# An attention and mixture-of-experts kernel: three lists of blocks in place of two, tables and gathers further ahead

## Chip, cores and metric

One core of a Trainium2 chip. The time is the device time of one execution in microseconds (us). The profile was taken of one execution.

## What is computed

The reference takes x (2 x 1024 tokens of width 256) through one layer of cross-attention and one layer of experts:

```python
x = x + attention(layernorm(x), ctx)        # 16 heads of 16, 77 keys, rope on q, head norms, softmax
xf = layernorm(x)                           # 2048 tokens
scores = softmax(xf @ gate_w)               # 8 experts, the two best kept, their weights normalised
h = gelu(xf @ w1[e] + b1[e])                # 256 -> 1024
y = h @ w2[e] + b2[e]                       # 1024 -> 256
out = x + sum over the two experts of weight * y
```

All arithmetic on the path is float32.

## The kernel before

**Attention, in pairs.** The 2048 tokens are 8 pairs (PAIRS) of two tiles of 128 rows. Every engine has its own program, a hand-written order of steps, and waits on semaphores. Step i of each engine works on pair i and on its neighbours: DVE turns the scores of pair i, adds the attention output to x for pair i-1 (`residual`), normalises it (`rows2`, the tile xn2), and routes pair i-2 (`route`, 17 small parts). SyncE (SP) stores both of these to DRAM (`rows_store`: acc_rows and xn2_rows).

**Routing.** `route` gives each of the 256 tokens of a pair two slots, one for each chosen expert, in `slot_table` (8 experts with room for 2048 entries each, 8 bytes an entry: token and weight). GpSimd (POOL) writes them with four indirect DMAs of 128 entries (`scatter`, L316). The counts of each expert run on from pair to pair.

**Blocks.** The expert layer works on 39 blocks (BLOCKS) of 128 slots of one expert. A list of blocks, `meta`, says for each block its expert and its first slot; `block_list` on DVE works it out from the counts. There are two lists: the first holds 9 blocks (EARLY), all of which are full once the pairs 0 to 3 are routed, the second the other 30, after the last pair.

**One block n** passes through these steps. SP: `table_load` (L259) brings the 128 entries to `table` (1 KB) and waits for them; `w1_load` (L255) brings the expert's w1 (1 MB) to one of three places of `w1b`. w2 of all experts stays in SBUF. POOL: `gather` (L367, L370) copies the token numbers to `gidx` and gathers 128 rows of xn2_rows to `xg`. PE: `xg_turn` (L691) transposes the rows, DVE's `turned` (L1218) copies them to `xgTs`, `up` (L707) multiplies by w1, ScalarE's `gelu` (L502) writes `hTs`, `down` (L721) multiplies by w2, DVE's `result` (L1226 to L1234) adds the bias and scales, and POOL's `add_back` (L377) adds the rows to acc_rows. A last DMA copies acc_rows to the output.

**Order around the change.** PE runs `up(n+1)`, `xg_turn(n+2)`, `down(n)` for each block. One buffer `xg` and one `gidx` serve all blocks, so that gather n can't be issued before `xg_turn(n-1)` is done. SP takes table n+3 and then, once `up(n)` is done, w1 of block n+3. The routing of the last two pairs is set among the first six blocks (UNROLLED), which are written out; the rest are loops. `slots` and `entry` have one buffer each, so that the routing of a pair waits at L1047 for the scatters of the pair before. SP's order between the parts is:

```python
for t in range(EARLY_PAIRS + 1):
    rows_store(t)
sp.wait_ge(s["meta_ready"], 1)
for n in range(W1_RING):
    w1_load(n, n)
sp.wait_ge(s["scattered"], 64 * EARLY_PAIRS)
for n in range(W1_RING):
    table_load(n)
rows_store(PAIRS - 3)
```

Of the kernel before, what the change touches and what calls it, by code (L numbers as in the profile page):

```python
# [7 lines left out]
I32 = mybir.dt.int32  # L8
# [28 lines left out]
EARLY_PAIRS = 4  # L37
EARLY = 4 * EARLY_PAIRS - (EXPERTS - 1)
UNROLLED = 6

BLOCK_STEPS = 2
W1_RING = 3

# [15 lines left out]
def xattn_moe_kernel(nc, x, ctx_in, wqT, q_b, wkvT, kv_b, qn_w, qn_b, kn_w, kn_b, woT, out_b,  # L59
# [8 lines left out]
    with ExitStack() as ctx:  # L68
# [3 lines left out]
        def sem(name):  # L72
# [32 lines left out]
                for b in range(BATCH)]  # L105
# [31 lines left out]
        slots = sb("slots", [P, 2, 2], I32)  # L137
        entry = sb("entry", [P, 2, 2, 2], I32)
        nblki = sb("nblki", [1, 2, EXPERTS], I32)
        taken = sb("taken", [1, EXPERTS])  # L140
# [8 lines left out]
        gidx, sidx = sb("gidx", [P, 1], I32), sb("sidx", [P, 1], I32)  # L149
        hTs = sb("hTs", [P, W1_RING, KF, P])  # L150
        xg, xgTs = sb("xg", [P, D]), sb("xgTs", [P, KD, P])
# [7 lines left out]
            pv_done o_ready oT_done oTs_ready a_done x1_ready xn2_ready xn2_stored  # L159
            acc_stored xn2_late acc_late late_filled xn2T_done xn2Ts_ready logits_done lsub_ready gexp_done mask_ready rank_done  # L160
            slots_ready pos_ready x_next padded scattered  meta_steps list_steps meta_ready
            table_in idx_ready gathered xgT_done xgTs_ready hT_done
# [4 lines left out]
                                       for n in ("s_done", "low_ready", "exp_done"))  # L167
        v_in = [sem(f"v_in{b}") for b in range(BATCH)]
# [4 lines left out]
        def rank_bank():  # L173
            return tail_bank[:, 2 * EXPERTS:4 * EXPERTS]

# [16 lines left out]
        def _(sp):  # L192
# [36 lines left out]
            sp.dma_start(xn2_rows[TOKENS:ROWS, :], on[:, 0, :]).then_inc(s["xn2_stored"], 16)  # L229
            sp.dma_start(acc_rows[TOKENS:ROWS, :], on[:, 0, :]).then_inc(s["acc_stored"], 16)  # L230
# [6 lines left out]
            sp.dma_start(xn2_rows[2 * P * EARLY_PAIRS:TOKENS, :],  # L237
                         x.rearrange("b s d -> (b s) d")[2 * P * EARLY_PAIRS:TOKENS, :]).then_inc(s["late_filled"], 16)

            def rows_store(t):  # L240
                kept = "stored" if t < EARLY_PAIRS else "late"
                if t == EARLY_PAIRS:
                    sp.wait_ge(s["late_filled"], 16)
# [3 lines left out]
                    xall[:, 2 * t:2 * t + 2, :]).then_inc(s["acc_" + kept], 16)  # L247
# [3 lines left out]
                    xn2[:]).then_inc(s["xn2_" + kept], 16)  # L251
# [25 lines left out]
            for n in range(W1_RING):  # L277
                table_load(n)
            rows_store(PAIRS - 3)
            rows_store(PAIRS - 2)  # L280
            next_loads(0, 0)
            rows_store(PAIRS - 1)
            for n in range(1, UNROLLED):
                next_loads(n, n % W1_RING)
            sp.wait_ge(s["meta_ready"], 2)
            sp.wait_ge(s["scattered"], 64 * PAIRS)
            with sp.Fori(UNROLLED // W1_RING, BLOCKS // W1_RING - 1) as m:
                for place in range(W1_RING):
                    next_loads(W1_RING * m + place, place)
            sp.wait_ge(s["added"], 16 * BLOCKS)  # L290
# [6 lines left out]
        def _(pool):  # L297
# [12 lines left out]
            def scatter(r, j):  # L310
# [4 lines left out]
                for k in range(2):  # L315
                    nc.gpsimd.indirect_dma_start(  # L316
                        slot_table, bass.IndirectOffsetOnAxis(ap=slots[:, j, k:k + 1], axis=0),
                        entry[:, j, k, :], None).then_inc(s["scattered"], 16)
# [42 lines left out]
            for i in range(-3, PAIRS):  # L361
                step(i)

            def gather(n):
                pool.wait_ge(s["table_in"], 16 * n + 16)
                settled(pool)
                nc.gpsimd.tensor_copy(gidx[:], table[:, bass.ds(n, 1), 0]).then_inc(s["idx_ready"], 1)  # L367
# [3 lines left out]
                    xg[:], None, xn2_rows, bass.IndirectOffsetOnAxis(ap=gidx[:, 0:1], axis=0)  # L371
                ).then_inc(s["gathered"], 16)
# [8 lines left out]
            def turn_of_rows(n):  # L381
                pool.wait_ge(s["xgT_done"], n)
                gather(n)
# [5 lines left out]
            pool.wait_ge(s["xn2_stored"], 16 + 16 * EARLY_PAIRS)  # L389
            pool.wait_ge(s["acc_stored"], 16 + 16 * EARLY_PAIRS)  # L390
# [6 lines left out]
            turn_of_rows(4)  # L397
            back(1)
            scatter(PAIRS - 2, 0)
            turn_of_rows(5)  # L400
            scatter(PAIRS - 2, 1)
            back(2)
            turn_of_rows(6)
            back(3)
            turn_of_rows(7)
            back(4)
            scatter(PAIRS - 1, 0)
            turn_of_rows(8)
            scatter(PAIRS - 1, 1)
# [910 lines left out]
```

## Time and profile before

| | |
|---|---|
| time, median of 3 runs | 523.03 us (521.29 to 524.63) |
| time of the profiled execution | 524.59 us |
| its span | 522.7 us |
| busy: PE / PE weight loads / DVE / ACT / POOL | 85% / 76% / 42% / 38% / 32% |
| mean granted TensorE clock | 0.951 |
| DMA | 73.27 MB, mean 140 GB/s |

The span begins with the first instruction and ends with the last. PE is the matmul engine, PEld its weight loads, DVE is VectorE, ACT is ScalarE, POOL is GpSimd, SPq the queue of SyncE, whose instructions are DMA issues. A time at the head of a row is the start in us from the span's start. L707 is line 707 of the kernel before.

### The profile page before, as it was taken

What the parts mean: (1) busy time and instruction counts of PE and PEld (TensorE: products, weight loads), DVE (VectorE), ACT (ScalarE), POOL (GpSimd) and SP (SyncE); (2) the same over time, 40 slices, a digit from 0 to 9 for tenths busy, and PEclk for the clock granted to TensorE, in tenths of its full rate; (3) what the DMA queues carried; (4) which work ended last, traced back from release to release, by engine and by line L of the source; (5) the groups of instructions that cost most, each with busy time, mean ns of one, the idle gap of its engine ahead of it and who ended that gap; (6) DMA issues with size and microseconds to landing.
All of it is one profiled execution on the core that took longest, in us unless ns stands there. A gap on an engine that the chain in (4) does not pass through costs nothing.

```text
span 522.7 us, 10537 instructions
## 1 busy us (share of the span) xinstructions
PE 442.6 (85%) x2928; PEld 396.5 (76%) x2929; DVE 218.2 (42%) x803; ACT 201.1 (38%) x691; POOL 168.1 (32%) x187
## 2 busy tenths in 40 slices
PE   4247999999999708886986999999999999999970
PEld 1135888878887607884985999999999999999960
DVE  5878889999998502321411112121121211212110
ACT  1107766776776403532131333223332233322310
POOL 2410011342433131351432443334434344333321
PEclk9859999999999958997998999999999999999996
DMA  6608991302203734466436666665666765667215
GB/s 164 174 8 155 355 351 42 41 22 21 42 23 106 137 71 142 137 117 160 115 20 192 200 191 195 196 200 160 159 190 194 201 163 158 189 192 195 37 20 171
DMA packets 58074, 73.27 MB, mean 140 GB/s; under 512 B 25350, under 2 KB 46240, under 8 KB 57856
## 3 DMA queue, kind: packets, MB, share of 16 engines
q1 hardware_dynamic: 49536, 62.69, 41.3%
q0 software_dynamic: 8512, 10.26, 12.1%
q8 instruction: 13, 0.21, 0.2%
q14 instruction: 13, 0.11, 0.1%
HBM read 63.16 MB, written 12.90 MB: 146 GB/s over the span
## 4 chain that ended last, share of the span: by engine, by line
PE 53%; DVE 22%; DMA 10%; issue 7%; POOL 3%; SPq 1%; POOLq 0%; DVEq 0%
PE bank L721 24%; PE bank L707 23%; DMA xg<-xn_rows,gidx 5%; DMA slot_table<-entry,slots 3%; DVE low L922 3%; PE bank L691 2%; PE bank L590 1%; DVE xn L811 1%; DMA sinw<-in 1%; PE bank L576 1%; DVE bst L800 1%; DVE qc L845 1%; POOL slot_table L316 1%; DVE qr L849 1%; DVE qr L869 1%
## 5 line engine op out<-in xcount | busy, mean ns | idle before, releaser
L502 ACT ACTIVATE hTs<-bank,b1s 128x128 f32<-128x128 f32 x312 | 88.6, 370 | 186.7 <-PE bank L707 178.4
L707 PEld LDWEIGHTS bank<-xgTs,w1b 128*128 128x128 f32 x1248 | 146.6, 194 | 5.4 <-issue 3.5
L707 PE MATMUL bank<-xgTs,w1b 128*128 128x128 f32 x1248 | 147.4, 277 | 3.0 <-issue 3.0
L721 PE MATMUL bank<-w2s,hTs 128*128 x624 | 145.3, 387 | 1.8 <-ACT hTs L502 0.9
L721 PEld LDWEIGHTS bank<-w2s,hTs 128*128 128x128 f32 x624 | 118.1, 194 | 18.1 <-issue 2.9
L377 POOL DMA_INDIRECT acc_rows<-ys,sidx x39 | 61.9, 1588 | 122.9 <-DVE gs L1234 115.4
L1226 DVE TENSOR_TENSOR yb<-bank,b2s 128x256 f32<-128x256 f32 x39 | 16.6, 425 | 130.2 <-PE bank L721 130.2
L447 ACT ACTIVATE probs<-bank,low 128x77 f32<-128x77 f32 x256 | 59.8, 348 | 3.4 <-DVE low L922 3.0
L1218 DVE COPY xgTs<-bank 128x256 f32<-128x256 f32 x39 | 16.5, 424 | 101.6 <-PE bank L691 101.5
L370 POOL DMA_INDIRECT xg<-xn_rows,gidx x39 | 39.4, 1010 | 32.7 <-POOL gidx L367 31.2
L316 POOL DMA_INDIRECT slot_table<-entry,slots x32 | 32.0, 1000 | 39.8 <-DVE slots L1060 29.0
L552 PE MATMUL bank<-kz,qTs 128*128 128x308 f32 (+2 forms) x128 | 41.4, 435 | 2.2 <-ACT probs L447 2.2
L301 POOL TENSOR_TENSOR bst<-bst,power 128x2 f32<-128x2 f32 x16 | 11.3, 708 | 98.7 <-DVE bst L805 94.9
L576 PE MATMUL bank<-vpack,pTs 128*128 128x136 f32 (+1 forms) x320 | 42.1, 281 | 1.0 <-ACT pTs L456 0.9
L576 PEld LDWEIGHTS bank<-vpack,pTs 128*128 128x128 f32 (+1 forms) x320 | 39.6, 190 | 2.7 <-ACT pTs L456 1.5
L691 PE MATMUL bank<-ident,xg 128*128 128x128 f32 x78 | 15.7, 285 | 23.1 <-DMA xg<-xn_rows,gidx 23.1
L922 DVE TENSOR_REDUCE low<-bank 128x6 f32<-128x462 f32 (+1 forms) x48 | 27.7, 577 | 4.0 <-PE bank L552 4.0
L691 PEld LDWEIGHTS bank<-ident,xg 128*128 128x128 f32 x78 | 9.8, 146 | 24.3 <-DMA xg<-xn_rows,gidx 13.1
L456 ACT COPY pTs<-bank 128x384 f32<-128x384 f32 x64 | 24.5, 446 | 3.6 <-PE bank L564 3.5
L552 PEld LDWEIGHTS bank<-kz,qTs 128*128 128x128 f32 x128 | 19.9, 194 | 4.5 <-ACT probs L447 3.1
L564 PE MATMUL bank<-ident,probs 128*128 128x128 f32 (+1 forms) x160 | 22.8, 273 | 0.4 <-issue 0.4
L564 PEld LDWEIGHTS bank<-ident,probs 128*128 128x128 f32 (+1 forms) x160 | 18.2, 139 | 4.0 <-issue 4.0
(138 smaller groups left out, 363.9 us busy)
## 6 DMA issues: line engine op xcount, KB each, us to landing
w1b<-in SPq DMA_DIRECT2D x39, 1024.0 KB
w2s<-in SPq DMA_DIRECT2D x8, 1024.0 KB, 12.2
acc_rows<-xall SPq DMA_DIRECT2D x8, 256.0 KB
xn_rows<-xn SPq DMA_DIRECT2D x8, 256.0 KB, 9.2
xall<-in SPq DMA_DIRECT2D x1, 1536.0 KB, 8.6
b2s<-in SPq DMA_DIRECT2D x1, 1024.0 KB, 11.3
table<-slot_table SPq DMA_DIRECT2D x39, 1.0 KB
xg<-xn_rows,gidx POOLq DMA_INDIRECT x39
```

The source lines that it names most:

```text
L316: nc.gpsimd.indirect_dma_start(slot_table, bass.IndirectOffsetOnAxis(ap=slots[:, j, k:k + 1], axis=0), entry[:, j, k, :], None).then_inc(s ...
L370: nc.gpsimd.indirect_dma_start(xg[:], None, xn2_rows, bass.IndirectOffsetOnAxis(ap=gidx[:, 0:1], axis=0)).then_inc(s["gathered"], 16)
L377: nc.gpsimd.indirect_dma_start(acc_rows, bass.IndirectOffsetOnAxis(ap=sidx[:, 0:1], axis=0), ys[:], None, compute_op=ALU.add).then_inc(s[" ...
L447: last = nc.scalar.activation(probs[:, j, h // HPC, h % HPC * KEYS:(h % HPC + 1) * KEYS], score_banks[third][:, (h - lo) * KEYS:(h - lo + ...
L502: last = nc.scalar.activation(hTs[:, place, j, :], hT_banks[a][:, (j % 4) * P:(j % 4 + 1) * P], ACT.Gelu, bias=b1s[:, bass.ds(KF * e + j, 1)])
L552: last = mm(score_banks[third][:, at:at + (hi - lo) * KEYS], qTs[:, lo // HPC, j * P:(j + 1) * P], kz[p // PAIRS_B][:, lo:hi, :].rearrange ...
L564: done = nc.tensor.transpose(turn_banks[part][0:hi - lo, (n - first) * P:(n - first + 1) * P], probs[:, j, c, lo:hi], ident[:])
L576: last = mm(o_bank[:, group * c:group * (c + 1)], pTs[0:hi - lo, c, n, :], vpack[b][0:hi - lo, c, n, :], start=n == 0, stop=n == len(PACKS ...
L691: last = nc.tensor.transpose(xg_bank[:, k * P:(k + 1) * P], xg[:, k * P:(k + 1) * P], ident[:])
L707: last = mm(hT_banks[j // 4][:, (j % 4) * P:(j % 4 + 1) * P], w1b[:, place, k, j * P:(j + 1) * P], xgTs[:, k, :], start=k == 0, stop=k == ...
L721: last = mm(y_bank[:, 0:D], hTs[:, place, j, :], w2s[:, bass.ds(KF * e + j, 1), :].rearrange("p a d -> p (a d)"), start=j == 0, stop=j == ...
L922: v.tensor_reduce(low[:, j, lo:hi], score_banks[third][:, 0:(hi - lo) * KEYS].rearrange("p (h n) -> p h n", n=KEYS), AX.X, ALU.min).then_i ...
```

## The change

`ROUTED = (4, 6, PAIRS)` gives three lists in place of two: 9 blocks after 4 pairs, 8 more after 6 pairs, 22 after the last. The stores of x and xn2 and the scatters have semaphores for each group, so that waits name a group. Tables are loaded six blocks ahead (TABLES_AHEAD); the first ones stand between the loads of single weights in SP's program, ahead of them. `xg` and `gidx` have three buffers, and gathers run five blocks ahead; `slots` and `entry` have two. POOL's last step (`scatter` of pair 5, `root_of_x1` of pair 6) is taken out of its loop and put behind the first gathers. `xg_turn(0)` stands ahead of the last `output_turn` on PE. The late routing on DVE is set earlier among the blocks, and 9 blocks are written out in place of 6.

```diff
-EARLY_PAIRS = 4
-EARLY = 4 * EARLY_PAIRS - (EXPERTS - 1)
-UNROLLED = 6
+ROUTED = (4, 6, PAIRS)
+LISTED = tuple(4 * r - (EXPERTS - 1) for r in ROUTED[:-1]) + (BLOCKS,)
+UNROLLED = LISTED[0]
+TABLES_AHEAD = 6
...
-            def next_loads(n, place):
-                table_load(n + W1_RING)
+            def next_weights(n, place):
                 sp.wait_ge(s["hT_done"], 2 * n + 2)
                 settled(sp)
                 w1_load(n + W1_RING, place)
+            def next_loads(n, place):
+                table_load(n + TABLES_AHEAD)
+                next_weights(n, place)
+            def listed(k):
+                sp.wait_ge(s["meta_ready"], k + 1)
+                for n in range(2):
+                    sp.wait_ge(scattered[n], 32 * ROUTED[k])
-            for t in range(EARLY_PAIRS + 1):
+            for t in range(ROUTED[0] + 1):
                 rows_store(t)
-            sp.wait_ge(s["meta_ready"], 1)
-            for n in range(W1_RING):
-                w1_load(n, n)
-            sp.wait_ge(s["scattered"], 64 * EARLY_PAIRS)
-            for n in range(W1_RING):
-                table_load(n)
+            listed(0)
+            table_load(0)
+            w1_load(0, 0)
+            table_load(1)
+            table_load(2)
             rows_store(PAIRS - 3)
+            w1_load(1, 1)
+            table_load(3)
             rows_store(PAIRS - 2)
+            w1_load(2, 2)
+            table_load(4)
+            table_load(5)
             next_loads(0, 0)
             rows_store(PAIRS - 1)
-            for n in range(1, UNROLLED):
-                next_loads(n, n % W1_RING)
-            sp.wait_ge(s["meta_ready"], 2)
-            sp.wait_ge(s["scattered"], 64 * PAIRS)
-            with sp.Fori(UNROLLED // W1_RING, BLOCKS // W1_RING - 1) as m:
+            for k in range(1, len(ROUTED)):
+                for n in range(max(1, LISTED[k - 1] - TABLES_AHEAD - 8), LISTED[k - 1] - TABLES_AHEAD):
+                    next_loads(n, n % W1_RING)
+                listed(k)
+            next_loads(LISTED[1] - TABLES_AHEAD, (LISTED[1] - TABLES_AHEAD) % W1_RING)
+            with sp.Fori(12 // W1_RING, (BLOCKS - TABLES_AHEAD) // W1_RING) as m:
                 for place in range(W1_RING):
                     next_loads(W1_RING * m + place, place)
+            for n in range(BLOCKS - TABLES_AHEAD, BLOCKS - W1_RING):
+                next_weights(n, n % W1_RING)
...
-            for i in range(-3, PAIRS):
+            for i in range(-3, PAIRS - 1):
                 step(i)
...
-            gather(0)
-            turn_of_rows(1)
+            rows_there(0)
+            gather(0, 0)
+            root_of_x1(PAIRS - 2)
+            gather(1, 1)
+            gather(2, 2)
+            for j in range(2):
+                scatter(PAIRS - 3, j)
+            next_gather(3, 0)
             root_of_x1(PAIRS - 1)
-            turn_of_rows(2)
-            turn_of_rows(3)
-            back(0)
...
+            next_gather(4, 1)
+            for n in range(UNROLLED):
+                if n + 5 == LISTED[0]:
+                    rows_there(1)
+                next_gather(n + 5, (n + 5) % W1_RING)
                 back(n)
+                if n in (1, 3):
+                    for j in range(2):
+                        scatter(PAIRS - 2 + n // 2, j)
+            rows_there(2)
...
+                if i == PAIRS - 1:
+                    pe.wait_ge(s["qTs_ready"], PAIRS)
+                    xg_turn(0, 0)
                 at(output_turn, i)
...
             def rows2(t):
-                if t <= EARLY_PAIRS:
-                    dve.wait_ge(s["xn2_stored"], 16 * t + 16)
-                else:
-                    dve.wait_ge(s["xn2_late"], 16 * (t - EARLY_PAIRS))
                 if t > 0:
+                    dve.wait_ge(xn2_stored[group_of(t - 1)], stores_of(t - 1))
                     dve.wait_ge(s["xn2T_done"], t)
...
                 elif n == 14:
                     c.sync()
-                    if t > 0:
-                        dve.wait_ge(s["scattered"], 64 * t)
+                    if t > 1:
+                        dve.wait_ge(scattered[t % 2], 64 * (t // 2))
...
                 if n == 3:
-                    routes(last, 0, 13)
-                if n == 4:
                     routes(last, 13, 14)
-                if n == 5:
+                turned(n + 2)
+                if n == 2:
+                    routes(last, 0, 9)
+                if n == 3:
                     routes(last, 14, 17)
-                    block_list(EARLY, BLOCKS - EARLY, True)
-                turned(n + 2)
                 result(n, expert_of(n))
                 if n == 0:
                     routes(late, 0, 13)
                 if n == 1:
                     routes(late, 13, 17)
+                    block_list(1)
+                if n == 2:
+                    routes(last, 9, 13)
+                if n == 4:
+                    block_list(2)
+                    dve.wait_ge(s["meta_ready"], 3)
```

## Rows read from the trace of the kernel before

**Rows 1.** Busy time in stretches: start:end, length, busy by engine, PEclk, DMA share, GB/s
```profile
163.00:182.00 19.00, 15.67 (x114) 13.46 (x113) 12.27 (x51) 11.22 (x43) 5.13 (x6) 1.00 0.71 166
182.00:195.60 13.60, 0.68 (x3) 0.29 (x2) 1.07 (x3) 0.59 (x1) 5.59 (x8) 0.62 0.32 68
195.60:285.70 90.10, 74.08 (x477) 67.48 (x478) 22.69 (x103) 28.05 (x81) 30.67 (x35) 0.93 0.54 127
285.70:503.00 217.30, 217.30 (x1498) 204.42 (x1497) 39.36 (x149) 68.59 (x240) 81.11 (x86) 1.00 0.62 171
```

**Rows 2.** Waits from 160 to 290 us: total, times, longest
```profile
PE bank L691 <- DMA xg<-xn_rows,gidx: 23.1, 5, 10.9
```

**Rows 3.** Instructions of PE in order: start, length, line, idle before and releaser
```profile
192.97 0.66 PE L691 MATMUL bank<-ident,xg 128*128 128x128 f32 x2 [10.95 <-DMA xg<-xn_rows,gidx]
195.64 5.33 PE L707 MATMUL bank<-xgTs,w1b 128*128 128x128 f32 x32 [2.01 <-issue]
200.81 1.89 PE L590 MATMUL bank<-wo,oTs 128*128 128x256 f32 x8
203.87 3.81 PE L707 MATMUL bank<-xgTs,w1b 128*128 128x128 f32 x32 [0.94 <-issue]
...
224.25 0.63 PE L584 MATMUL bank<-ident,xn 128*128 128x128 f32 x4 [1.36 <-DVE pos L1041]
...
280.06 0.44 PE L691 MATMUL bank<-ident,xg 128*128 128x128 f32 x2 [4.61 <-DMA xg<-xn_rows,gidx]
280.34 5.34 PE L721 MATMUL bank<-w2s,hTs 128*128 x16
```

**Rows 4.** The chain that ended last, from 150 to 290 us: start, length
```profile
169.51 10.53 DMA slot_table<-entry,slots
...
228.45 0.79 PE bank L590 x8
...
230.72 10.94 DMA xg<-xn_rows,gidx
...
285.67 3.57 PE bank L707 x32
```

**Rows 5.** The same chain over the whole span, a block's second product
```profile
289.46 3.46 PE bank L721 x16
```

**Rows 6.** Instructions of DVE in order
```profile
180.13 0.16 DVE L1048 TENSOR_TENSOR entry<-top,gs 128x4 f32<-128x4 f32 x1 [2.35 <-DMA slot_table<-entry,slots]
...
180.88 0.42 DVE L936 TENSOR_TENSOR on<-bank,rden 128x256 f32<-128x256 f32 x1
194.47 0.73 DVE L811 TENSOR_SCALAR xn<-xall,bst 128x256 f32<-128x256 f32 x2 [13.16 <-DMA xn_rows<-xn]
```

**Rows 7.** DMA issues of SP in order: start, length of the issue
```profile
164.59 2.75 SPq L255 DMA_DIRECT2D w1b<-in  x3
168.12 16.97 SPq L259 DMA_DIRECT2D table<-slot_table  x3
...
190.82 1.30 SPq L249 DMA_DIRECT2D xn_rows<-xn  x1
...
271.83 0.37 SPq L259 DMA_DIRECT2D table<-slot_table  x1
274.64 0.38 SPq L255 DMA_DIRECT2D w1b<-in  x1
```

**Rows 8.** DMA issues of SP in the steady part
```profile
301.14 0.38 SPq L255 DMA_DIRECT2D w1b<-in  x1
302.40 0.37 SPq L259 DMA_DIRECT2D table<-slot_table  x1
307.47 0.38 SPq L255 DMA_DIRECT2D w1b<-in  x1
```

**Rows 9.** Instructions of POOL in order
```profile
181.51 1.03 POOL L316 DMA_INDIRECT slot_table<-entry,slots  x1 [8.50 <-DVE slots L1060]
...
187.37 1.00 POOL L370 DMA_INDIRECT xg<-xn_rows,gidx  x1 [0.83 <-POOL gidx L367]
```

More of the change, by code:

```diff
@@ L136, in xattn_moe_kernel @@
         posk = sb("posk", [P, 2, 2, EXPERTS])
[L137 to L140, printed above, removed]
+        slots = sb("slots", [P, 2, 2, 2], I32)
+        entry = sb("entry", [P, 2, 2, 2, 2], I32)
+        counts, nblki = sb("counts", [1, len(ROUTED), EXPERTS], I32), sb("nblki", [1, EXPERTS], I32)
+        taken, more = sb("taken", [1, EXPERTS]), sb("more", [1, EXPERTS])
         nblk, ends, begins, offs, places, rises = (sb(n, [1, EXPERTS])[:] for n in
@@ L158, in xattn_moe_kernel @@
             qsq_done qr_ready qT_done qTs_ready pT_done pTs_ready
[L159 to L162, printed above, removed]
+            pv_done o_ready oT_done oTs_ready a_done x1_ready xn2_ready
+            late_filled xn2T_done xn2Ts_ready logits_done lsub_ready gexp_done mask_ready rank_done
+            slots_ready pos_ready x_next padded  meta_steps list_steps meta_ready
+            table_in idx_ready xgT_done xgTs_ready hT_done
             gelu_done y_done yb_ready block_steps y_ready added out_stored""".split()
@@ L167, in xattn_moe_kernel @@
                                        for n in ("s_done", "low_ready", "exp_done"))
+        scattered = [sem(f"scattered{n}") for n in range(2)]
+        xn2_stored, acc_stored = ([sem(f"{n}_stored{k}") for k in range(len(ROUTED))] for n in ("xn2", "acc"))
+        gathered = [sem(f"gathered{n}") for n in range(W1_RING)]
         v_in = [sem(f"v_in{b}") for b in range(BATCH)]
@@ L174, in rank_bank, with group_of, stores_of @@
             return tail_bank[:, 2 * EXPERTS:4 * EXPERTS]
+        def group_of(t):
+            return [t < r for r in ROUTED].index(True)
+        def stores_of(t):
+            k = group_of(t)
+            return 16 * (t + 2) if k == 0 else 16 * (t + 1 - ROUTED[k - 1])
         def count_bank():
@@ L379, in add_back, with next_gather @@
                     compute_op=ALU.add).then_inc(s["added"], 16)
-            def turn_of_rows(n):
-                pool.wait_ge(s["xgT_done"], n)
-                gather(n)
+            def next_gather(n, place):
+                pool.wait_ge(s["xgT_done"], n - W1_RING + 1)
+                gather(n, place)
             def back(n):
@@ L651, in keys_turn, with xg_turn @@
                 last.then_inc(s["kT_done"], 1)
+            def xg_turn(m, place):
+                pe.wait_ge(gathered[place], 16 * m + 16)
+                for k in range(KD):
+                    last = nc.tensor.transpose(xg_bank[:, k * P:(k + 1) * P], xg[:, place, k * P:(k + 1) * P], ident[:])
+                last.then_inc(s["xgT_done"], 1)
             def step(i):
@@ L684, in _ @@
                 step(i)
-            def xg_turn(n):
-                if isinstance(n, int) and n == 0:
-                    pe.wait_ge(s["qTs_ready"], PAIRS)
-                pe.wait_ge(s["gathered"], 16 * n + 16)
-                for k in range(KD):
-                    last = nc.tensor.transpose(xg_bank[:, k * P:(k + 1) * P], xg[:, k * P:(k + 1) * P], ident[:])
-                last.then_inc(s["xgT_done"], 1)
             def expert_of(n):
@@ L774, in _ @@
                 if n + 2 < BLOCKS:
[L775 removed]
+                    xg_turn((n + 2) // W1_RING, (n + 2) % W1_RING)
                 down(n, n % W1_RING, e)
@@ L893, in block_list @@
                 m.sync()
-                if later:
-                    m(v.tensor_tensor(offs, taken[:], begins, ALU.subtract))
-                else:
-                    m(v.tensor_scalar(offs, begins, -1.0, None, ALU.mult))
-                    m(v.tensor_scalar(taken[:], begins, -1.0, float(EARLY), ALU.mult, ALU.add))
+                m(v.tensor_tensor(offs, taken[:], begins, ALU.subtract))
+                m(v.tensor_scalar(more[:], begins, -1.0, float(number), ALU.mult, ALU.add))
                 m(v.tensor_reduce(metaf[:, 0, 0:number], g, AX.X, ALU.add))
@@ L902, in block_list @@
                                          op0=ALU.mult, op1=ALU.add))
-                if not later:
-                    m(v.scalar_tensor_tensor(out=taken[:], in0=taken[:], scalar=0.0, in1=nblk,
-                                             op0=ALU.max, op1=ALU.min))
+                m(v.scalar_tensor_tensor(out=more[:], in0=more[:], scalar=0.0, in1=nblk,
+                                         op0=ALU.max, op1=ALU.min))
                 m(v.tensor_copy(meta[:, 0, first:first + number], metaf[:, 0, 0:number]))
@@ L1140, in _ @@
             prep(v.memset(cum[:], 0.0))
+            m(v.memset(taken[:], 0.0))
             dve.wait_ge(s["wkv_in"], 16)
```

136 lines of the change are left out of this document (59 added, 77 removed).

## Prediction

> **What bounds the kernel now.** I read the stretches first, then PE's own order of instructions, then who releases it. From 285.7 to 503 us PE is busy for 217.30 of 217.30 us at full clock [rows 1]. There a block costs `up` 3.57 and `xg_turn` to the start of `down`, together 3.79 (285.67 to 289.46), and `down` 3.46: 7.25 us [rows 4, 5]. Thirty blocks at 7.25 are 217.5, so nothing else has a say there. No part of the change takes a matmul away, and this stretch, the 163 us ahead of the expert part and the tail behind 503 have nothing to give. What the change can move lies between 163 and 285.7 us.
>
> In that piece, look at the idle times ahead of the transposes of gathered rows (L691): 23.1 us in five waits, all for the gather's DMA [rows 2]. The largest is at the start: PE ends attention at 182.0, is idle for 10.95 us, turns the first rows at 192.97 and begins the first `up` at 195.64 [rows 3]. The clock drops with it: 0.62 granted on average from 182 to 195.6 [rows 1], that is between the levels of 2.4 and 1.2 GHz, and the first `up` takes 5.16 us (195.64 to 200.80) in place of 3.57 [rows 3, 4]. The last wait, 4.61 us at 280.06, is for block 9, the first of the second list; `down(7)` behind it takes 5.34 at a fallen clock [rows 3].
>
> **Why the first gather is late.** Follow it backwards. Its DMA is issued at 187.37, right behind the scatters of pair 5, which begin at 181.51 after POOL waited 8.50 us for the slots [rows 9]. The slots waited for DVE, which at L1048 waited for the scatters of pair 4 [rows 6]; these landed 10.53 us after the last was issued [rows 4], because the DMA engines moved 3 MB of w1 (issued from 164.59) at the same time [rows 7]. Tables 0 to 2, issued from 168.12 on behind the same weights, took SP 17 us [rows 7]. So two chains, through POOL and through SP, end near 186, and neither needs the data that it waits for: pairs 0 to 3 were scattered long before.
>
> **Part 1, tables between single weights, POOL's last step taken behind the gathers, two buffers for entry.** The new `table_load(0)` takes the place of the first weight at 164.6. A lone table costs SP 2.81 us up to the next issue (271.83 to 274.64) [rows 7]: w1(0) is issued at 167.4. A table behind a weight costs 5.07 (302.40 to 307.47) [rows 8]: table 1 is there at about 173, table 2 at 176, and rows_store(5), which waited until 190.82 [rows 7], goes at 176 to 177. POOL issues gather 0 right behind pair 4's scatters, at about 171.5. It took 5.60 us before, from its issue at 187.37 to the turn at 192.97 [rows 3, 9]; a gather caught beside scatters and a weight took 10.94 [rows 4]. With these two as bounds it is there between 177 and 182.5. I take 178, since w1(0) alone is in flight at that time and not 3 MB.
> DVE no longer waits at L1048 (2.35 us) [rows 6]. `rows2(6)` waited 13.16 us for the store of pair 5; that store took 3.65 us from 190.82 to the instruction that it let go at 194.47 [rows 6, 7], so issued at 176.7 it is there at 180.4, before DVE comes to it. What is late next is attention itself: DVE's last output tile ends at 181.30 at present [rows 6]; it was queued behind the slots, and I take 180.9. From the start of `rows2(6)` to that of `up(0)` are 1.17 us (194.47 to 195.64, `turned(0)` in it) [rows 3, 6], so `up(0)` starts at about 182.2 instead of 195.64: **13.4 us** gained. `xg_turn(0)` lies ahead of `output_turn(7)` but in the idle time of PE before DVE's output; if gather 0 is late it holds the last attention turn too (rival 2).
>
> **Part 2, from `up(0)` to `down(7)`.** Before, 84.7 us (195.64 to 280.34) [rows 3]. Counted from PE's work at full clock: 9 times `up` 3.57 = 32.1, 7 times `down` 3.46 = 24.2, eight `xg_turn` at 0.22 (3.79 less 3.57) = 1.8 [rows 4, 5]; from the end of the first `up` to the start of the second 3.06 (200.81 to 203.87, output projection and one turn) [rows 3]; two turns of rows at 0.63 and the wait of 1.36 ahead of the one at 224.25 [rows 3], which stays, because it is for `pos` of pair 6 behind `result(1)`; two gates at 0.79 [rows 4]; ranks 0.2 (my allowance for ten tiny matmuls). Sum: 32.1 + 24.2 + 1.8 + 3.1 + 1.3 + 1.4 + 1.6 + 0.2 = 65.7. `down(7)` starts at 182.2 + 65.7 = 247.9 and takes 3.46, not 5.34. So 32.4 us up to its start and **1.9** in it: 34.3.
> This holds if gathers and weights keep up. Gathers: 3 and 4 are issued at about 186 and 193, behind pair 5's scatters and `root_of_x1(7)`, for turns at about 202 and 212; later ones are three turns ahead of their use. Even 10.94 us of landing fits. List 2 is worked out in `result(1)`'s wake, near 210, when SP has tables 7 and 8 to do; table 9 is at hand by about 217 for a turn near 237. List 3 is there by about 236, ahead of table 17. Both are under matmuls: a list is about 3 us of DVE, which is 25% busy here (22.69 of 90.1) [rows 1]. If that cover went, each would cost its 3 us.
> Weights: SP's chain is serial, and four extra tables now stand in it early. w1(1) is issued at 178 and is wanted at 189, w1(2) at 186 for 198, w1(3) behind tables 4 to 6 at 199 for 207, w1(4) behind pair 7's store and table 7 at 206 for 215. A weight takes 5.07 less table handling, about 4.5. The margins are 6, 7, 3.5 and 4.5 us. The cost is thus 0 if the DMA is as in rows 8, and up to 7 us more where scatters meet a weight (10.53 for scatters, 10.94 for the gather, against 4 to 5) [rows 4]: pair 5's meet w1(1), pair 6's w1(4), pair 7's a weight with more margin. A gain is excluded here, as PE's work is a floor. I take 1.5 us, nearer the clean end, since one weight is in flight at a time, as in rows 8.
>
> **Part 3, rest.** The list's three extra DVE operations, the memset of `taken`, nine blocks written out instead of six: under 0.3 us by the instruction times of DVE in rows 6 (0.16 each), taken as 0. Gathers five ahead change nothing in the steady part, where PE never waits [rows 1]. Registers of the new loops on POOL and SP lie on engines with idle time there.
>
> **Sum.** 34.3 less 1.5 = 32.8. On the profiled execution, 524.6 - 32.8 = 491.8 us; its own time is 1.6 above the median of the runs, so for a median 490.2. I say **490.5**. Its own range, with part 2's and gather 0's bounds, is 487 to 496.
>
> **Rivals.**
> 1. *The weights become the bound among the first blocks.* SP has to wait for each table, and a scatter beside a weight stretches both. For it: 10.53 and 10.94 us [rows 4], thin margins of 3.5 us for w1(3). Against it: three places, and SP's round of 5.07 + 1.26 = 6.33 (301.14 to 307.47) [rows 8] is below 7.25, so a delay is made good in later blocks. Two stalls of 4 to 5 us with a slow `up` or `down` (1.8 each, as 5.34 against 3.46) [rows 3, 5] give 12 less the 1.5 already taken: about 500, range 496 to 504. The Trainium skill ("DMA: Bandwidth & Descriptors", section "Queues, rings and completion order") says that a DMA engine takes turns between its rings packet by packet, and that a completion increment lands only after all earlier writes of that DMA engine, whichever ring they came from. By that rule a gather and a scatter have no fast lane beside a weight; the 10.94 us of rows 4 agree.
> 2. *The first gather binds still.* If it lands at 188 as one issued at 177 behind the scatters would, `xg_turn(0)` holds `output_turn(7)` and with it DVE: `up(0)` at 190 or so, at the low clock: 8 + 1.6 more, 500. Against it: POOL has only pair 4's four issues before it.
> 3. *The clock falls between attention and `up(0)`.* From 180 to 182 PE would have idle time and six transposes. First `up` at 5.16 and not 3.57: 1.6 more, 492. From 163 to 182 PE is 82% busy with 1.00 granted [rows 1], so a short gap alone does not bring it down; after 10.95 us it did. The skill ("TensorE: Matmul & The Clock Gate", section "Part 4: PE-mode transpose") says that transposes don't count as busy for the clock in the way that matmuls do; by that the fall is likelier. No run here shows transposes alone.
> 4. *Slower: SP's round becomes longer than PE's in the steady part.* SP's round is a weight, a table and their waits. It is 6.33 us today where nothing holds it [rows 8]; if gathers that are five ahead fall beside the weights, so that the table's part of 5.07 grows to 7.4, the round is 8.66 us, 1.41 x 30 = 42 us over the span: 491.8 + 42 = 534. It turns to a loss from a round of about 8.35 us on (1.1 x 30 = 33). Against it: POOL's issue time in a block is set by the same `xgT_done` and `y_ready` as before, so that the phases stay.
> 5. *The lists don't do what they say*: block 9 or 17 waits still, because a list or its scatters come late. 4.61 + 1.9 [rows 3] stay: 497.
>
> **Chances.** Forecast (487 to 496, with rival 3 in it) 0.62; rival 1 0.2; rival 2 0.06; rival 5 0.06; slower 0.03; no change within 1% (rivals 1 and 2 at their worst together) 0.03. A difference of 1%, some 5 us, is about what a measurement can tell here. The range 486 to 500 leaves out the worst of rival 1 and the slower one.
>
> **What would show it.** PE: idle before the first L691 under 1.5 us, first `up` near 182 and at 3.6 us; `down(7)` near 249; no DMA as releaser of L691; 7.25 per block after. SP: first table at 164.6, the weights one at a time; the waits of SP for tables longer than for `hT_done`. POOL: gather 0 issued ahead of pair 5's scatters. The prediction is wrong if L707 has idle times put down to `w1b` or to issue (rival 1), if the first L691 starts after 184 (rival 2), or if the rate after block 9 isn't 7.25 (rival 4).

## The result and the profile after

| | before | changed |
|---|---|---|
| median of 4 runs each, us | 522.16 (520.24 to 524.63) | 503.32 (501.62 to 506.57) |
| ratio, 95% interval | | 0.9643 (0.9606 to 0.9681) |
| profiled execution: time / span, us | 524.59 / 522.7 | 503.40 / 501.4 |
| mean granted clock | 0.951 | 0.960 |

The change makes the kernel 18.8 us faster (21.2 us between the two profiled executions), where about 32 were forecast. 503.3 lies above the range of 486 to 500. One profiled execution below, that of the experiment `both`, was disturbed, and nothing is read from it.

Busy time by stretch, changed kernel; columns as in [rows 1]:
```profile
163.00:182.00 19.00, 15.90 (x117) 13.66 (x116) 12.38 (x52) 11.43 (x44) 8.18 (x11) 1.00 0.42 87
182.00:195.60 13.60, 10.17 (x67) 9.74 (x68) 3.17 (x10) 3.81 (x10) 5.98 (x8) 0.87 0.49 150
195.60:264.00 68.40, 60.31 (x409) 56.09 (x408) 23.30 (x117) 24.65 (x72) 29.79 (x33) 0.95 0.63 161
264.00:481.00 217.00, 217.00 (x1499) 204.64 (x1498) 39.19 (x149) 68.41 (x240) 78.64 (x82) 1.00 0.63 175
```
The steady part is the same 217 us, only 21.1 us earlier: `up(9)` starts at 264.55 instead of 285.67. The gap of [rows 1] from 182 to 195.6 is filled for the most part, PE is busy for 10.17 us of it instead of 0.68. But from 195.6 to 264 PE is still idle for 8 us and its clock is not full. PE in order (L686 is the turn of gathered rows, L738 `up`, L752 `down`):
```profile
180.04 0.38 PE L686 MATMUL bank<-ident,xg 128*128 128x128 f32 x2
184.49 5.44 PE L738 MATMUL bank<-xgTs,w1b 128*128 128x128 f32 x32 [2.75 <-DVE xgTs L1238]
189.76 1.89 PE L620 MATMUL bank<-wo,oTs 128*128 128x256 f32 x8
...
215.16 1.08 PE L614 MATMUL bank<-ident,xn 128*128 128x128 f32 x4 [6.21 <-DVE pos L1059]
216.04 5.30 PE L738 MATMUL bank<-xgTs,w1b 128*128 128x128 f32 x32
221.18 0.96 PE L620 MATMUL bank<-gw,xn2Ts 128*128 128x8 f32 x8
...
249.51 3.84 PE L738 MATMUL bank<-xgTs,w1b 128*128 128x128 f32 x32 [1.70 <-DMA w1b<-in]
...
261.10 3.62 PE L752 MATMUL bank<-w2s,hTs 128*128 x16
```
Against [rows 3]: the first turn has no wait at all (10.95 us before), and no turn of gathered rows waits any more (23.1 us in [rows 2]). `down(7)` starts at 261.10 instead of 280.34. Two other waits have come: 6.21 us for `pos` (1.36 in [rows 3]), with turn and product at the low clock behind it, and 1.70 us for a weight. The first product takes 5.27 us (184.49 to 189.76), as slow as before (5.16), behind waits of 0.66 and 2.75 us.

Behind the wait for `pos` stands a chain over four engines. DVE, then POOL, then SP (L1250 writes `sidx`, L1254 signals that a block's rows are ready, L404 is the add-back, L394 and L397 the gather, L271 a table, L267 a weight):
```profile
201.76 0.06 DVE L1254 MEMSET gs<- 128x2 f32 x1
...
214.27 0.15 DVE L1250 COPY sidx<-table 128x1 int32<-128x1 int32 x1 [4.83 <-DMA acc_rows<-ys,sidx]
```
```profile
193.25 0.99 POOL L397 DMA_INDIRECT xg<-xn_rows,gidx  x1 [0.82 <-POOL gidx L394]
...
200.13 0.18 POOL L394 COPY gidx<-table 128x1 int32<-128x1 int32 x1 [5.14 <-issue]
...
206.20 1.64 POOL L404 DMA_INDIRECT acc_rows<-ys,sidx  x1 [0.30 <-DMA table<-slot_table]
```
```profile
167.22 0.40 SPq L267 DMA_DIRECT2D w1b<-in  x1
168.40 10.18 SPq L271 DMA_DIRECT2D table<-slot_table  x2
...
180.45 0.46 SPq L261 DMA_DIRECT2D xn_rows<-xn  x1
181.96 0.39 SPq L267 DMA_DIRECT2D w1b<-in  x1
183.11 0.38 SPq L271 DMA_DIRECT2D table<-slot_table  x1
...
194.12 0.39 SPq L267 DMA_DIRECT2D w1b<-in  x1
195.26 9.68 SPq L271 DMA_DIRECT2D table<-slot_table  x3
207.18 0.40 SPq L267 DMA_DIRECT2D w1b<-in  x1
```
`result(1)` needs the add-back of block 0 to have landed, as `ys` and `sidx` have one buffer. Its rows were ready at 201.8, but on POOL it is queued behind gathers 4 and 5, and these wait for tables that SP loads one by one behind w1(2). So it is issued at 206.20 and lands at 214.27. The weights are issued at 167, 182, 194 and 207 us: one in 13 us, where PE wants one in about 8. The start of PE moved 11 us forward, but the weights did not: w1(3) to w1(6) are issued at 207.2, 216.8, 226.4 and 234.4 us, 4 to 6 us later than in the kernel before (201.8, 212.7, 220.0 and 229.3), and w1(8) at 252.2 instead of 253.0. The DMA pieces of the chain that ended last, start and time to landing, show what SP waits for:
```profile
164.64 1.73 DMA table<-slot_table
168.40 9.00 DMA table<-slot_table
178.22 1.71 DMA table<-slot_table
195.26 4.72 DMA table<-slot_table
...
206.20 8.04 DMA acc_rows<-ys,sidx
221.33 5.45 DMA slot_table<-entry,slots
227.63 5.89 DMA table<-slot_table
235.91 3.88 DMA table<-slot_table
241.81 9.53 DMA table<-slot_table
252.22 4.94 DMA w1b<-in
```
A table alone takes 1.7 us; behind a weight 3.9 to 5.9; with a weight, scatters and a gather in flight, 9.0 and 9.5.

### The profile page after: what moved, and what is told of

It reads as the page before. It is cut to its first block, busy times and chain, and to the rows that moved or that the text cites. A ratio compares the mean times of both kernels' runs of the same rounds, so it can differ in the third digit from the quotient of the medians.

```text
span 501.4 us, 10353 instructions
## 1 busy us (share of the span) xinstructions
PE 440.1 (88%) x2929; PEld 395.6 (79%) x2930; DVE 221.8 (44%) x827; ACT 200.9 (40%) x691; POOL 168.1 (34%) x187
## 4 chain that ended last, share of the span: by engine, by line
PE 52%; DVE 24%; DMA 14%; issue 4%; SPq 3%; POOL 1%; POOLq 0%; DVEq 0%; ACT 0%; another core or an unknown queue 0%
PE bank L738 23%; PE bank L752 21%; DMA table<-slot_table 8%; DVE low L944 3%; DMA acc_rows<-ys,sidx 2%; DMA w1b<-in 2%; DVE xn L838 2%; PE bank L620 1%; PE bank L606 1%; PE bank L686 1%; PE bank L572 1%; DVE bst L827 1%; DVE qc L872 1%; DVE qr L876 1%; DMA slot_table<-entry,slots 1%
## 5 line engine op out<-in xcount | busy, mean ns | idle before, releaser
L738 PEld LDWEIGHTS bank<-xgTs,w1b 128*128 128x128 f32 x1248 | 148.2, 196 | 8.6 <-issue 4.1
L738 PE MATMUL bank<-xgTs,w1b 128*128 128x128 f32 x1248 | 149.3, 279 | 5.6 <-DVE xgTs L1238 2.7
L752 PE MATMUL bank<-w2s,hTs 128*128 x624 | 141.2, 379 | 0.7 <-DVE yb L1246 0.7
L752 PEld LDWEIGHTS bank<-w2s,hTs 128*128 128x128 f32 x624 | 115.5, 190 | 15.2 <-issue 1.1
L404 POOL DMA_INDIRECT acc_rows<-ys,sidx x39 | 62.0, 1590 | 130.6 <-DVE gs L1254 120.7
L397 POOL DMA_INDIRECT xg<-xn_rows,gidx x39 | 39.3, 1007 | 31.9 <-POOL gidx L394 31.9
L614 PE MATMUL bank<-ident,xn 128*128 128x128 f32 x64 | 10.8, 295 | 11.3 <-DVE pos L1059 6.2
L394 POOL COPY gidx<-table 128x1 int32 (+1 forms) x39 | 9.0, 230 | 31.8 <-PE bank L686 14.2
```

The lines of the kernel that those rows point to most:

```text
L397: nc.gpsimd.indirect_dma_start(xg[:, place, :], None, xn2_rows, bass.IndirectOffsetOnAxis(ap=gidx[:, place:place + 1], axis=0)).then_inc(g ...
L404: nc.gpsimd.indirect_dma_start(acc_rows, bass.IndirectOffsetOnAxis(ap=sidx[:, 0:1], axis=0), ys[:], None, compute_op=ALU.add).then_inc(s[" ...
L738: last = mm(hT_banks[j // 4][:, (j % 4) * P:(j % 4 + 1) * P], w1b[:, place, k, j * P:(j + 1) * P], xgTs[:, k, :], start=k == 0, stop=k == ...
L752: last = mm(y_bank[:, 0:D], hTs[:, place, j, :], w2s[:, bass.ds(KF * e + j, 1), :].rearrange("p a d -> p (a d)"), start=j == 0, stop=j == ...
```

## Experiments

All ratios are to the kernel before on the same chip, with 95% intervals. The kernels were run four times each, before_tables_first six times and two_lists eight. Medians of different chips stand in one column, so the ratios are the ones to compare.

| kernel | median us | ratio | second product of block 7 starts |
|---|---|---|---|
| changed | 503.3 | 0.9643 (0.9606 to 0.9681) | 261.1 |
| back0_first | 505.4 | 0.964 (0.9599 to 0.968) | 264.1 |
| tables_first | 505.8 | 0.9672 (0.9618 to 0.9727) | 260.6 |
| both | 505.2 | 0.963 (0.9579 to 0.9682) | |
| scatters_first | 504.6 | 0.963 (0.9582 to 0.9678) | 261.7 |
| tables_unwaited | 501.4 | 0.9609 (0.9568 to 0.965) | 255.8 |
| unwaited_tables_first | 495.9 | 0.9518 (0.9463 to 0.9572) | 251.3 |
| no_late_scatters | 495.0 | 0.9492 (0.945 to 0.9535) | 252.8 |
| before_tables_first | 526.4 | 1.0074 (1.004 to 1.0108) | 281.4 |
| changed_again | 507.9 | 0.97 (0.9627 to 0.9773) | 266.0 |
| two_lists | 518.0 | 0.9911 (0.9876 to 0.9946) | 273.4 |
| turn_before_list | 494.1 | 0.9471 (0.9401 to 0.9542) | 250.5 |
| turn_before_list_no_scatters | 490.6 | 0.9376 (0.9325 to 0.9428) | 248.2 |

changed_again is the changed kernel once more, on the chip of the last three. It was expected at 503 to 505 us and a ratio of 0.964 and came at 507.9 and 0.97, so a difference of 0.6% between two sets is no effect of an edit.

**Each new wait by itself.** back0_first, on POOL:
```diff
-                next_gather(n + 5, (n + 5) % W1_RING)
-                back(n)
+                if n == 0:
+                    back(n)
+                next_gather(n + 5, (n + 5) % W1_RING)
+                if n > 0:
+                    back(n)
```


> The changed kernel, with block 0's add-back issued by POOL ahead of gather 5 instead of behind it; nothing else. In the changed kernel PE waited 6.21 us ahead of the turn of pair 7's rows, for pos, which stood behind result(1), which waited for add-back 0: ready at 201.8 us, issued at 206.2 behind gather 5 (which waited for its table), landed at 214.3 behind w1 of block 3. Theory A (the queue order of POOL): the add-back is issued at about 202.2, before w1(3) is asked for at 207.2, and lands by 206; PE's wait falls to the 1.4 us of the kernel before, and the next product runs at full clock. Theory B (the next thing is late anyway): w1(3), issued at 207, is then wanted at about 210.5 and there at 212.5 to 213.5, so that PE waits 2 to 3 us for it; the gain is 3.5 to 5 us against the changed kernel (503.3), about 499. Theory C (the DMA engines alone set the landing, whatever the issue): add-back 0 lands after 212 still and the time stays within 1 us of 503.

tables_first, on SP:
```diff
             table_load(0)
-            w1_load(0, 0)
             table_load(1)
             table_load(2)
             rows_store(PAIRS - 3)
+            w1_load(0, 0)
             w1_load(1, 1)
```


> The changed kernel, with tables 0, 1, 2 and the store of pair 5 ahead of w1(0) in SP's program (w1(0) stood between tables 0 and 1). In the changed kernel table 1 took 9.0 us behind w1(0), and the store of pair 5, 16 us later than it could go, held DVE's rows2(6) by 2.14 us and with it the first product. Theory A (a table behind a weight is what cost it): the three tables take 2.8 us each, the store goes at about 173, w1(0) at 174.5 and is there by 179.5; the first product starts at 182.2 in place of 184.5, and if the idle time ahead of it (3.4 us in all) was what dropped the clock, it takes 3.6 us instead of 5.3: 2.3 + 1.7 = 4 us, 499.5. Theory B (the first gather is slow by itself and holds the tables' completions): table 1 or 2 still takes over 5 us without a weight in flight, and the gain is under 1 us. The wait for pos stays at about 6 us in both.

> Both edits together: the tables first and add-back 0 ahead of gather 5. If the two waits are separate, the gains add: 4 + 4 = 8 us, about 495. If SP's serial queue is the one limit behind both (w1(3) behind tables 4, 5 and 6), the second gain turns into a wait for w1(3) of the same size and the sum is no more than 5 us, 498.

None of the three gains anything, where 4 us each and 5 to 8 together were expected. PE of back0_first:
```profile
212.72 0.63 PE L617 MATMUL bank<-ident,xn 128*128 128x128 f32 x4 [1.36 <-DVE pos L1062]
215.30 5.47 PE L741 MATMUL bank<-xgTs,w1b 128*128 128x128 f32 x32 [1.96 <-DMA w1b<-in]
...
228.26 5.46 PE L741 MATMUL bank<-xgTs,w1b 128*128 128x128 f32 x32 [2.98 <-DMA w1b<-in]
```
The wait for `pos` is back at 1.36 us, as theory A said, and theory B's wait for w1(3) is there, 1.96 us; a second one for w1(4) follows, each with a product at the low clock. The gain of theory B did not come: the first product there started 1.2 us later than in the changed kernel and took longer (6.4 us), and `down(7)` came 3 us later. The add-back itself was issued 2.0 us ahead of w1(3) and landed after 3.8 us; in the changed kernel it was 1.0 us ahead and took 8.0.

In tables_first, tables 1 and 2 took 5.57 and 4.15 us with no weight in flight, beside pair 4's scatters and the first gathers, so that theory B is borne out there: the weight in front was not all that slowed them. Table 3, behind two weights, took 10.45 us. The first product waits for its weight instead:
```profile
186.12 5.44 PE L738 MATMUL bank<-xgTs,w1b 128*128 128x128 f32 x32 [4.20 <-DMA w1b<-in]
```
A wait removed here turns into a wait for a weight: the waits of PE show what is late at that point, not what sets the pace.

**One part of the change undone.** scatters_first puts POOL's last step (root of pair 6, scatters of pair 5) back ahead of the first gather.

> The changed kernel with one part undone: POOL issues the root of pair 6 and the scatters of pair 5 in its loop again, ahead of the first gather. Theory: the slots of pair 5 are ready at 178.3 (no wait for the scatters of pair 4 any more), four scatters take POOL until 183.5, gather 0 is issued at 184.5 and lands at 188 or later, so the first product starts at about 190 or later in place of 184.5, at the low clock: 5.5 to 8 us slower than the changed kernel, 509 to 511. Rival: if what matters is the tables and the second buffer of the slots alone, it costs 1 us or less, 504.

```profile
192.63 0.66 PE L683 MATMUL bank<-ident,xg 128*128 128x128 f32 x2 [13.39 <-DMA xg<-xn_rows,gidx]
194.11 5.71 PE L735 MATMUL bank<-xgTs,w1b 128*128 128x128 f32 x32
...
220.21 0.63 PE L611 MATMUL bank<-ident,xn 128*128 128x128 f32 x4 [1.36 <-DVE pos L1056]
...
261.70 3.62 PE L749 MATMUL bank<-w2s,hTs 128*128 x16
```
The theory was wrong. The first product does start 9.6 us later, more than expected, and yet `down(7)` begins at 261.7 against 261.1 and the time is the same. The rival's number is right; its reason, that the tables and the second buffer alone matter, isn't shown by it. PE starts late and then waits for nothing but the 0.94 us behind the first product, as in every run, and the 1.36 us: SP issues the weights at nearly the same times as in the changed kernel (166.3, 181.7, 194.3, 206.1), so that they lie ready when PE comes to them. So 9.6 us of the early start of PE, which is 13.4 of the 34.3 us of my sum, are worth nothing while the weights come as they do.

**What sets the weights' pace.** tables_unwaited gives the tables one semaphore for each of three places, so that SP need not wait for each:
```diff
+                if not (isinstance(m, int) and m == 0):
+                    sp.wait_ge(table_in[place], 16 * m)
+                    settled(sp)
...
-                             ).then_inc(s["table_in"], 16)
-                sp.wait_ge(s["table_in"], 16 * n + 16)
-                settled(sp)
+                             ).then_inc(table_in[place], 16)
```


> The changed kernel, in which SP no longer waits for each table to land: tables have one semaphore for each of three places, POOL waits for the place, and SP waits only for the table three blocks before it. Order and number of the DMAs are the same. State of the case: the first product may start at 184, 186 or 194 us and the add-back may be early or late, and block 7 begins its second product at 259 to 262 us all the same. Theory S (SP's serial chain supplies the weights): in the changed kernel the weights of blocks 0 to 8 are issued 9.6 us apart on average from 182 to 240, where the steady part has 6.3, since SP stood 60 us in waits for tables. Without these, w1(3) is issued at about 190 and w1(4) at 197, no L707-type product waits for w1b, the wait for pos shrinks because tables 4 and 5 come early, and the second product of block 7 starts at 248 to 252: 9 to 12 us less than the changed kernel, 492 to 495. Theory D (the 16 DMA engines, with the scatters and code loads on them, supply the weights): the issues come earlier, the landings do not; less than 2 us gained, 502 to 504.

SP no longer waits for tables; from 155 to 262 us it waits longest for PE. Its longest totals, first of the changed kernel, then of this one:
```profile
SPq L195 <- DMA table<-slot_table: 60.3, 13, 8.6
```
```profile
SPq L196 <- PE bank L742: 35.5, 7, 9.3
```
No product waits for a weight, and in its profile `down(7)` starts 5.3 us earlier. But that was the fastest of its four runs (497.9 us). The median of 501.4 us lies between the theories, and its interval overlaps the changed kernel's, so this edit alone isn't shown to gain. The first two weights, issued at 165.09 and 169.82, are now in flight with the first gather, which takes 11.8 us from its issue at 170.83 (PE waits 3.25 us for it), and at block 7 PE waits 2.84 us for DVE's turn:
```profile
243.28 5.16 PE L742 MATMUL bank<-xgTs,w1b 128*128 128x128 f32 x32 [2.84 <-issue]
```
The next run, unwaited_tables_first, puts tables 0 to 5 and the store of pair 5 ahead of the three first weights as well, and takes in back0_first's edit:

> As tables_unwaited, and tables 0 to 5 and the store of pair 5 ahead of the first weights, which then go together, and add-back 0 ahead of gather 5. Theory S: first product at 182.2 to 184, no wait for w1(0) to w1(3), wait for pos 1.4 us: 2 to 4 us less than tables_unwaited, 489 to 492. Theory D: 3 MB of weights in one piece meet the scatters of pair 4 and 5 as in the kernel before, the first gathers and the store land late; the same as tables_unwaited or up to 5 us more.

```profile
183.71 3.81 PE L745 MATMUL bank<-xgTs,w1b 128*128 128x128 f32 x32 [0.66 <-DVE xgTs L1245]
...
251.31 3.62 PE L759 MATMUL bank<-w2s,hTs 128*128 x16
```
495.9 us, a ratio 0.0125 below the changed kernel's, with intervals that don't meet. `both` has the same two edits in shorter form (tables 0 to 2 ahead, the add-back ahead) with a wait for each table, and gains nothing. As far as these runs go, the gain takes both the order and the unwaited tables. The first product takes 3.65 us (to 187.36) at full clock, `pos` costs 1.36, no product waits for a weight. This is 4 to 7 us above what theory S gave.

**The scatters.** no_late_scatters leaves out the twelve scatter DMAs of pairs 5 to 7; their waits are set to what is left.

> The changed kernel without the twelve scatter DMAs of pairs 5, 6 and 7 (their table entries stay at the padding value, so rows of these pairs are not added to the output); lists, tables, weights, gathers and products are all still done. Theory D: scatters stretch a weight load from 3.6 us to 9 us and hold its completion; without them the weights come on time and the second product of block 7 starts at 250 or before: 8 us or more gained, below 496. Theory S: SP's waits for tables behind a whole weight stay (4.5 to 5 us each against 8 to 10), so only part of it goes: 2 to 5 us gained, 498 to 501.

```profile
211.30 0.63 PE L614 MATMUL bank<-ident,xn 128*128 128x128 f32 x4 [1.65 <-DVE pos L1059]
```
That is PE's only wait between `down(0)` and the steady part. SP still waits 58.1 us for tables, nearly as long as the 60.3 above, but there are 15 tables in that time instead of 13. Twelve DMAs of 128 entries of 8 bytes cost 8 us of 503. Theory D was right on the time, below 496 us, though `down(7)` came at 252.8 and not by 250; theory S's 498 to 501 us did not come. Both are at work, as I read it: the serial queue makes the supply thin, and the scatters break it. The last two rows of the table point the same way. There tables are not waited for, and the same twelve scatters cost less, 3.5 us by the medians (494.1 against 490.6) and 5 by the ratios, with intervals that overlap. The run without scatters takes away their data, their issues on POOL (1.27 us apart, 15 us in all) and the waits for them, and doesn't tell these apart. Add-backs take a median of 6.3 us to land in the changed kernel from 195 to 262 us (5.0 to 8.0), and 4.1 (3.8 to 7.0) here.

**The same part in the kernel before.** before_tables_first sets tables 0 to 2 and the store of pair 5 ahead of the three weights there.

> The kernel before with one part of the change alone, in SP's order: tables 0 to 2 and the store of pair 5 go ahead of the first three weights. The scatters of pair 4 then no longer share the DMA engines with 3 MB. Theory: they land at about 173 instead of 180, DVE does not wait at L1048, the slots of pair 5 are ready at 178.3 and gather 0 is issued at 185 instead of 187.4: 2 to 3 us; the wait for block 9's table (4.6 us and the slow product behind it) stays, so 519 to 521 against 523. Rival: the weights are now late (w1(0) after 176, three of them by 188) and meet pair 5's scatters, and nothing is gained or 1 to 2 us lost.

It is 0.7% slower, not 2 to 4 us faster; the rival said that nothing would be gained or 1 to 2 us lost. Gather 0 is issued at 185.39, as expected, but the three weights are now issued from 179.15 on and are in flight with pair 5's scatters and with it: PE waits 14.49 us for it instead of 10.95.

**The middle list.**

> The changed kernel with the middle list undone: lists of 9 and 30 blocks, all else as changed. Table 9 then needs the list that DVE makes after result(4), near 240 us, and the scatters of pair 7, while w1(6) stands behind table 9 in SP's program. Theory S (SP's serial queue): w1(6) is issued near 250 instead of 234, PE waits for it 12 us or more and runs slow after it: 513 to 520. Rival (lists are worked out in time with or without the middle one): within 2 us of the changed kernel.

```profile
253.52 5.31 PE L738 MATMUL bank<-xgTs,w1b 128*128 128x128 f32 x32 [13.84 <-DMA w1b<-in]
```
```profile
225.21 0.38 SPq L267 DMA_DIRECT2D w1b<-in  x1
246.06 0.37 SPq L271 DMA_DIRECT2D table<-slot_table  x1
248.67 0.38 SPq L267 DMA_DIRECT2D w1b<-in  x1
```
As theory S said: w1(6) is in the first list, but queued behind table 9, and goes at 248.67. Against the changed kernel's two ratios (0.9643 and 0.97) the middle list is worth 11 to 14 us, given tables six ahead; without it a gain of 0.9% is left.

**The floor.** turn_before_list moves DVE's `turned(7)` ahead of the third list:

> unwaited_tables_first (495.9 us) with DVE's turn of block 7's rows moved ahead of the third list. There PE waited 1.66 us for it (2.84 and a product at the low clock in tables_unwaited), because the turn stood behind result(4), which waited for add-back 3, and behind 3.3 us of list. Expected: that wait goes, 1.5 to 3 us, 493 to 494.5. If instead a weight is what comes late there, nothing changes.

> turn_before_list without the twelve scatter DMAs of pairs 5 to 7 (their rows are not added to the output). All waits named so far are taken away here, so it measures the prediction's floor: first product at 182 to 184, 65.7 us of PE's work up to the second product of block 7, which starts at 248 to 250; 488 to 491 us. If the second product of block 7 starts after 253 though nothing waits, the count of PE's work was wrong.

turn_before_list, with all its work done, is the fastest complete kernel: 494.1 us, 5.3% below the kernel before. Against unwaited_tables_first the intervals overlap, so that its own edit isn't shown to gain. The time fell where it was expected, but the wait did not go: PE still waits 1.32 us at that place (1.66 before), since DVE comes to the turn only behind `result(4)`. PE of turn_before_list_no_scatters:
```profile
182.51 3.81 PE L745 MATMUL bank<-xgTs,w1b 128*128 128x128 f32 x32 [0.52 <-DVE xgTs L1245]
...
206.71 0.63 PE L621 MATMUL bank<-ident,xn 128*128 128x128 f32 x4 [1.36 <-DVE pos L1066]
...
248.20 3.62 PE L759 MATMUL bank<-w2s,hTs 128*128 x16
```
From 182.51 to 248.20 are 65.69 us, where I had counted 65.7. Its 490.6 us are what I had forecast for the changed kernel: my number was the floor, without the late scatters and with SP's waits gone. Its four runs lie within 0.8 us (490.24 to 490.99), those of the changed kernel over 501.6 to 510.8 in its two sets: the spread goes with the waits for DMAs. changed_again has them in other places than the first profile (3.11 us for `pos`, 2.68, 1.22 and 4.66 for weights).

## Why the prediction was wrong

- *What bounds the kernel, and where the change can act*: right. 217.0 us steady as 217.3 in [rows 1]; all of the gain lies ahead of it.
- *Why the first gather was late*: right as a reading, and the gather came even earlier than said: PE turns its rows at 180.04 without a wait. Its worth was misjudged. scatters_first shows that with this supply of weights a start that is 9.6 us later costs nothing.
- *Start of `up(0)` at 182.2*: 184.49. Table 1 took 9.00 us behind w1(0) and beside pair 4's scatters and gather 0, not 5.07 less handling, and the store of pair 5 went at 180.45 instead of 176.7.
- *Rival 3* came true: the clock fell in 0.66 + 2.75 us of idle time and the first product took 5.27 us. In turn_before_list the same six transposes stand ahead of it, two before a wait of 0.66 us and four before one of 0.67, and the product takes 3.65. So here it was the idle time and not the transposes. The Trainium skill ("TensorE: Matmul & The Clock Gate", section "Part 4: PE-mode transpose") says that transposes don't count as busy for the clock in the way that matmuls do. The 3.65 us show that these six did not bring the clock down; no run shows a longer row of transposes.
- *PE's work from there to `down(7)`, 65.7 us*: right, 65.69 in turn_before_list_no_scatters.
- *"The cost is thus 0 ... and up to 7 us more where scatters meet a weight. I take 1.5 us, nearer the clean end"*: this is the step that failed. I had w1(1) to w1(4) issued at 178, 186, 199 and 206 us; they were issued at 182.0, 194.1, 207.2 and 216.8. `down(7)` came 13.2 us later than 247.9, where this term has 1.5 and at most 7 us. The pieces: start 2.3, clock of the first product 1.7, `pos` 6.21 less 1.36 = 4.85, turn and product at the low clock behind it 2.0, weights 1.88 (1.70 and 0.18), together 12.7. The last three, 8.7 us, are what the term should have held. I had read each weight's margin from one pass of SP's queue with tables at 5.07 us from the steady part, where there are no scatters; the margins of 3.5 and 4.5 us were gone with the first table of 9 us. The steady part was read too kindly as well. In rival 1 I took SP's round as 6.33 us from one pass, 0.9 us below PE's 7.25. Over 25 blocks of the kernel before, from 300 to 480 us, SP waited thus:
```profile
SPq L182 <- DMA table<-slot_table: 100.0, 26, 4.4
SPq L182 <- PE bank L707: 10.4, 19, 0.9
```
So SP had some 0.4 us to spare in a block (10.4 / 25), half of what I used, and a delay is made good slowly. And I had kept the wait for `pos` at 1.36 us because it stands behind `result(1)`, without asking what is queued ahead of the add-back on POOL, which `result(1)` needs, once gathers run five ahead.
- *Rival 1* named the mechanism (weights, tables that SP waits for, and scatters) and 496 to 504 us, at a chance of 0.2; 503.3 lies in it. It had two stalls of 4 to 5 us for weights. PE waited for weights only 1.88 us, and its one large stall was for `pos`, behind the add-back, which rival 1 did not name. That its range held is thus in part luck, though back0_first shows that waits for w1(3) and w1(4) stand right behind that stall. The Trainium skill ("DMA: Bandwidth & Descriptors", section "Queues, rings and completion order") says that a DMA engine takes turns between its rings packet by packet. The trace agrees as to direction: the add-back, issued at 206.20 and followed by w1(3) at 207.18, landed after 8.04 us, against 3.8 us in back0_first with 2.0 us ahead of w1(3). That a completion waits for earlier writes of other rings can't be seen in these two, since both were issued ahead of the weight.
- *The lists* were in time as said; two_lists shows what the middle one is worth, 11 to 14 us, which my sum had nowhere by itself.
- *Steady part unchanged, no slower case*: right.

What stays open: how much of the 8 us of the scatters goes through the weights' own transfer, how much through the landing of tables and add-backs queued beside them, and how much through POOL's time to issue them and the waits for them. The runs take all of these away together.

## What to carry to other kernels

When a wait at the head of a pipeline is removed, ask for the rate at which the inputs behind it are supplied over the same stretch, not only for the first one: here the start moved by 11 us and the supply of weights did not (w1(8) by 0.8 us). Cost a serial queue that waits for each small transfer behind a large one with the landings of that very stretch (here 3.9 to 9.5 us), since every link pays them. A semaphore for each place takes the wait away, but only with the small transfers ahead of the large ones did that gain here. When gathers are moved ahead on an in-order queue, look at what was behind them, as the add-back here.

## What the runs showed of the hardware

- A DMA of 1 KB lands in 1.7 us alone and in 9.0 to 9.5 us with a 1 MB load, a gather and scatters in flight. Beside scatters and gathers with no weight in flight it took 5.57 and 4.15 us (tables_first).
- Twelve scatters of 128 entries of 8 bytes, 12 KB in all, cost 8 us of 503 where SP waits for each table (0.9643 against 0.9492), and 3.5 to 5 us where it doesn't (0.9471 against 0.9376, intervals that overlap).
- An add-back issued 2.0 us ahead of a 1 MB load landed after 3.8 us, one 1.0 us ahead after 8.0.
- PE's clock held over waits of 0.66 and 0.67 us with six transposes before and between them (3.65 us for the 32 matmuls of a product), and fell with waits of 0.66 and 2.75 us and the same transposes (5.27 us).
- With the weights short, the end of the stretch stayed in place: first products at 184.5, 186.1 and 194.1 us gave a `down(7)` at 261.1, 260.6 and 261.7.
